# A graph layer's candidate bias: written under the sums by VectorE in place of a matmul

## What was changed

The matmul of the candidate's input bias leaves `input_gates`. In its place VectorE writes the left half of the bank ahead of the candidate's input sums: the count/count column times a bias that is spread over all partitions once before the loop (`b2_wide`), plus `n_wide`. ScalarE's copy is left with the right half only, and stands behind the gates' tanh in its list.

```diff
+            ones_r = tb("ones_r", [P, P], F32R)
+            b2_wide = tb("b2_wide", [P, D], F32)
...
+                    nc.vector.memset(ones_r[:, :].bitcast(F32), 1.0).then_inc(ones_made, 1)
...
-                        nc.tensor.matmul(b_n[c % 2][:, 0:D], bias_rows, gi_bias[:, 2 * D:3 * D], start=False, stop=False, skip_group_check=True)
+                        pe.wait_ge(S["in_put"], XS * u + (c + 1))
                         split_product(b_n[c % 2][:, 0:D], *mean_parts(c), wc, 2 * D, 3 * D, False, True, True).then_inc(S["n_done"], 1)
...
+                    pe.wait_ge(ones_made, 1)
+                    nc.tensor.matmul(b_pre[:, 0:D], ones_r[:, :], gi_bias[:, 2 * D:3 * D], start=True, stop=True).then_inc(wide_summed, 1)
+                    pe.wait_ge(wide_copied, 1)
...
                         if c >= 2:
-                            act.wait_ge(S["cand_in_done"], XS * u + (c - 1))
-                        nc.scalar.activation(b_n[c % 2][:, :], n_wide[:, :], ACT.Copy).then_inc(S["n_put"], 1)
+                            act.wait_ge(S["u_done"], XS * u + (c - 1))
+                        nc.scalar.activation(b_n[c % 2][:, D:2 * D], n_wide[:, D:2 * D], ACT.Copy).then_inc(S["n_put"], 1)
...
+                    act.wait_ge(wide_summed, 1)
+                    nc.scalar.activation(b2_wide[:, :], b_pre[:, 0:D], ACT.Copy).then_inc(wide_copied, 1)
                     with act.If(rounds["ACT"] <= FAST):
-                        run(act, ((-1, mean_high), (1, x_high), (1, copy_sel_t), (0, silu), (-5, second_norm), (2, widen_sel), (0, put_n), (-1, gates), (0, scale_sum), (-1, candidate)), -2, NT + 5)
+                        run(act, ((-1, mean_high), (1, x_high), (1, copy_sel_t), (0, silu), (-5, second_norm), (2, widen_sel), (-1, gates), (0, put_n), (0, scale_sum), (-1, candidate)), -2, NT + 5)
...
+                    def put_in(u, c):
+
+                        dve.wait_ge(S["mean_ready"], XS * u + (c + 1))
+                        dve.wait_ge(wide_copied, 1)
+                        dve.wait_ge(S["hn_done"], XS * u + (c + 1))
+                        if c >= 2:
+                            dve.wait_ge(S["cand_in_done"], XS * u + (c - 1))
+                        nc.vector.scalar_tensor_tensor(out=b_n[c % 2][:, 0:D], in0=b2_wide[:, :], scalar=mean[:, c % 2, D:D + 1], in1=n_wide[:, 0:D],
+                                                       op0=ALU.mult, op1=ALU.add).then_inc(S["in_put"], 1)
...
                         run(dve, ((-5, shift_row), (-4, residual_stats), (-1, mean_low), (-4, residual_stats_there),
-                                  (-2, gated_difference), (-4, residual_moments), (2, select), (-2, new_state), (1, x_low),
+                                  (-1, put_in), (-2, gated_difference), (-4, residual_moments), (2, select), (-2, new_state), (1, x_low),
```

More of the change, by code:

```diff
@@ L712, in build @@
             m_low = tb("m_low", [P, D], F32R)
+            ones_r = tb("ones_r", [P, P], F32R)
+            b2_wide = tb("b2_wide", [P, D], F32)
+            wide_summed = sem("wide_summed")
+            wide_copied = sem("wide_copied")
+            ones_made = sem("ones_made")
             b_rz = banks[0:2]
@@ L807, in _ @@
                         nc.vector.tensor_tensor(further_i[:, 1, :], more_f[:, 1, :], more_f[:, 0, :], ALU.subtract).then_inc(further_done, 1)
-            names = ("n_put slot_ready sel16_ready sel_ready selt_copied xt_done xh_done xl_done "
+            names = ("n_put in_put slot_ready sel16_ready sel_ready selt_copied xt_done xh_done xl_done "
                      "pre_done pre_ready sum_done inv_done mean_ready mt_done mh_done ml_done hn_done rz_done n_done "
@@ L1255, in _ @@
                     with dve.Else():
-                        in_turn(dve, (select, x_low, add_destinations, further, number, inverse, mean_low, reset_gate,
+                        in_turn(dve, (select, x_low, add_destinations, further, number, inverse, mean_low, put_in, reset_gate,
                                       candidate_input, gated_difference, new_state, state_stats, state_stats_there, apart, state_moments,
```

## The computation

```python
h = jnp.concatenate([x[row], x[col]], axis=-1)
msgs = jax.nn.silu(h @ W1.T + b1) @ W2.T + b2
agg = jax.ops.segment_sum(msgs, row, num_segments=n_nodes)
cnt = jax.ops.segment_sum(jnp.ones((row.shape[0], 1), x.dtype), row, num_segments=n_nodes)
agg = agg / (cnt + 1e-08)
gi = agg @ w_ih.T + b_ih
gh = x @ w_hh.T + b_hh
r = jax.nn.sigmoid(i_r + h_r)      # i_*, h_*: the thirds of gi and gh
z = jax.nn.sigmoid(i_z + h_z)
n = jnp.tanh(i_n + r * h_n)
x_new = (1.0 - z) * n + z * x
# inner layer norm with gamma and beta; then out = layernorm(x + that)
```

## Where the time went without the edit

| | before |
|---|---|
| time, median of 3 runs (lowest to highest) | 3385.95 us (3385.86 to 3385.99) |
| the profiled execution: its time / its span | 3385.89 us / 3384.2 us |
| PE busy | 3308.3 us (98%), 22,746 matmuls |
| PEld busy | 2970.7 us (88%) |
| DVE busy | 2963.7 us (88%), 10,198 instructions |
| ACT busy | 2364.6 us (70%) |
| POOL busy | 2622.2 us (77%) |
| the chain that ended last | PE 70% of the span |

### Its profile

One profiled execution on the slowest core, in us unless ns is written; L12 is line 12 of the kernel. 1 busy time (PEld: TensorE's weight loads), 2 busy tenths in 40 slices (PEclk: granted clock), 3 DMA queues, 4 the chain that ended last, 5 costly groups with the idle time before them and its releaser, 6 DMA issues.

```text
span 3384.2 us, 90152 instructions
## 1 busy us (share of the span) xinstructions
PE 3308.3 (98%) x22746; PEld 2970.7 (88%) x22747; DVE 2963.7 (88%) x10198; ACT 2364.6 (70%) x5982; POOL 2622.2 (77%) x3189
## 2 busy tenths in 40 slices
PE   6999999999899999999999999999999999999998
PEld 5888888888689998999999989998999999999997
DVE  5888888888679998999999989998999899999998
ACT  4666666666477777777777777777777777777776
POOL 3666666666678888888888888888888888888886
PEclk9999999999999999999999999999999999999999
DMA  5666666666534444444444434343443434434432
GB/s 171 240 239 235 241 234 242 230 241 236 193 112 130 124 127 124 127 129 124 128 126 127 129 122 129 124 127 123 128 128 124 129 125 128 129 124 127 129 123 89
DMA packets 271311, 517.69 MB, mean 153 GB/s; under 512 B 55335, under 2 KB 157767, under 8 KB 258857
## 3 DMA queue, kind: packets, MB, share of 16 engines
q1 hardware_dynamic: 214984, 414.38, 36.6%
q0 software_dynamic: 56288, 102.89, 9.8%
HBM read 311.44 MB, written 205.62 MB: 153 GB/s over the span
## 4 chain that ended last, share of the span: by engine, by line
PE 70%; issue 1%; POOL 1%; DVE 1%; ACT 0%; DMA 0%; SPq 0%; POOLq 0%; DVEq 0%; ACTq 0%
PE bank L932 48%; PE bank L989 4%; PE bank L967 3%; PE bank L966 3%; PE bank L981 3%; PE bank L976 3%; PE bank L995 3%; PE bank L919 2%; PE bank L998 1%; PE bank L921 1%; POOL sb_msg_l L1297 0%; POOL sb_got L1278 0%; DMA sb_part<-xa_rows 0%; POOL sb_rstd L1317 0%; DVE sb_stats L1160 0%
## 5 line engine op out<-in xcount | busy, mean ns | idle before, releaser
L1278 POOL DMA_INDIRECT sb_got<-xb_rows,sb_slot x782 | 796.2, 1018 | 145.7 <-issue 132.5
L630 POOL DMA_INDIRECT edge_table<-sb_pay,sb_index x586 | 575.6, 982 | 196.3 <-issue 189.3
L932 PE MATMUL bank<-sb_whh,sb_xh 128*128 128x512 f32 (+1 forms) x3128 | 707.7, 348 | 0.0
L932 PE MATMUL bank<-sb_wc,sb_mh 128*128 128x512 f32 (+1 forms) x3128 | 682.6, 340 | 0.0
L1297 POOL TENSOR_TENSOR sb_msg_l<-sb_msg,sb_msg_h 128x512 fp32r<-128x512 f32 x391 | 493.9, 1263 | 130.5 <-ACT sb_msg L1041 128.4
L932 PEld LDWEIGHTS bank<-sb_wc,sb_mh 128*128 128x128 f32 x3128 | 507.4, 188 | 89.9
L932 PEld LDWEIGHTS bank<-sb_whh,sb_xh 128*128 128x128 f32 x3128 | 480.0, 190 | 35.4
L1079 ACT ACTIVATE sb_mean<-bank,sb_inv 128x258 f32<-128x258 f32 x391 | 187.1, 478 | 426.4 <-DVE sb_inv L1176 426.4
L932 PE MATMUL bank<-sb_whh,sb_xl 128*128 128x512 f32 (+1 forms) x1564 | 403.9, 340 | 0.0
L932 PE MATMUL bank<-sb_wc,sb_ml 128*128 128x512 f32 (+1 forms) x1564 | 402.9, 338 | 0.0
L1291 POOL TENSOR_TENSOR sb_diff<-sb_xs,sb_cand 128x256 f32<-128x256 f32 x391 | 329.4, 842 | 60.7 <-ACT sb_cand L1072 47.9
(11 more groups left out here) (148 smaller groups left out, 9329.6 us busy)
## 6 DMA issues: line engine op xcount, KB each, us to landing
sb_part<-xa_rows SPq DMA_DIRECT2D x390, 256.0 KB, 2.7
xa_rows<-sb_parts SPq DMA_DIRECT2D x97, 1024.0 KB
sb_xs<-in_x_dram SPq DMA_DIRECT2D x390, 128.0 KB, 2.0
out_dram<-sb_out_sb SPq DMA_DIRECT2D x390, 128.0 KB, 1.9
sb_x<-in_x_dram SPq DMA_DIRECT2D x97, 512.0 KB
xb_rows<-sb_rows SPq DMA_DIRECT2D x97, 512.0 KB, 2.7
sb_got<-xb_rows,sb_slot POOLq DMA_INDIRECT x782
edge_table<-sb_pay,sb_index POOLq DMA_INDIRECT x586
```

The source lines that it names most:

```text
L630: pool.indirect_dma_start(table, bass.IndirectOffsetOnAxis(ap=index[:, c % 2, n:n + 1], axis=0), pay[:, c % 2, n:n + 1], None, bounds_chec ...
L932: mm = nc.tensor.matmul(bank, left(k), right[:, k, a:z], start=first and n == 0, stop=last and n == 5, skip_group_check=put)
L1278: pool.indirect_dma_start(got[:, c % 3, r * D:(r + 1) * D], None, xb_rows, bass.IndirectOffsetOnAxis(ap=slot[:, (c // GROUP) % 2, r, c % G ...
```

## Forecast, written ahead of the run

The prediction took TensorE to bound the loop: 3386 us, less 47 for the matmul, plus 1 for the matmul and copy ahead of the loop, plus 5 for new waits on TensorE, gave 3345 us, range 3336 to 3370 us.

## On the chip

Slower: a run takes 4.4% more time than it did.

| | before | after |
|---|---|---|
| time, median (lowest to highest) | 3385.97 us (3385.86 to 3386.38, 4 runs) | 3533.49 us (3532.02 to 3535.15, 4 runs) |
| the profiled execution: span | 3384.2 us | 3531.5 us |
| DVE busy | 88% | 93% |
| PE busy | 98% | 94% |

The changed kernel is slower: the ratio of after to before is 1.0436, 95% interval 1.0417 to 1.0454. That is 147.5 us more, where 41 us less were forecast.

The account below looks back on a forecast made before the run.

Parts of the forecast that it names:

- TensorE bounds the loop, and one matmul less a tile saves 47 us: Loop over 391 tiles: TensorE busy 697.18 of 700.00 us; dropping one of 41 matmuls saves 0.12 us a tile, 47 us.
- The operation costs VectorE 0.39 us: Added VectorE operation in each tile: 0.39 us from start to start, as the nearest in form, fitting 0.60 us idle.
- VectorE's load becomes about 6.02 us a tile, under TensorE's 6.11 us: Loop tile: with the added 0.39 us VectorE's load is about 6.02 us, against a TensorE load of 6.11 us.
- The operations after the tanh start no later than before: VectorE after the gates' tanh: the wait, 156.3 us in 2100 us, shrinks, so later operations should start no later.
- The strongest way to the other side, 3406 us: VectorE's path from sums to mean: 0.39 us falls whole on it, about 3406 us; slower by over 0.2% had chance 0.08.

## Looking back

### Why the prediction was wrong

The main cause of the 147.5 us: some of VectorE's operations are held until a large elementwise operation of GpSimd ends, and the added operation turns one short hold in three tiles into two long ones. The names in what follows: on VectorE the residual (writes `sb_o_sb`), the gated difference (`sb_zd`), the select (`sb_sel`, two operations a tile) and the new state (`sb_xn`); on GpSimd the difference of state and candidate (`sb_diff`) and the message operation (`sb_msg_l`). The added operation alone, with nothing else changed, took the kernel from 3386 to 3525 us. The changed kernel with GpSimd's difference of state and candidate cut to 2 columns of 256 took 3342 us, 191 us less, and no operation of VectorE was held in it.

- **"TensorE bounds the loop, and one matmul less a tile saves 47 us" was right for the kernel before.** With only the matmul left out it took 3341.8 us, 44.6 us less.
- **"The operation costs VectorE 0.39 us" was right.** From its start to the next one's are 0.39 to 0.40 us in each of 245 tiles with GpSimd's two large operations cut to 2 columns, and 0.43 us in the mean of the changed kernel. Its duration was 483 and 514 ns, and a like one took 481 ns before.
- **"VectorE's load becomes about 6.02 us a tile, under TensorE's 6.11 us" is the step that failed.** It is 6.46 us, and a tile takes 6.61 us. The durations of the other operations were taken over from before, but they depend on when they run. In the mean over all tiles the residual is 771 ns in place of 479 without holds, the gated difference 610 in place of 419, the two selects 330 each in place of 236, the new operation 514 in place of 483: 0.70 us a tile. Before, the same sum was 0.24 us (residual 637, selects 275). Then 5.64 + 0.39 + 0.46 = 6.49 us, close to 6.46. With GpSimd's two large operations narrowed, the same VectorE list came to 5.89 us, and the kernel to 3334 us.
- **"The operations after the tanh start no later than before" looked in the wrong place.** The tiles without a hold take 6.13 us in the mean, close to the 6.11 us forecast for TensorE. But the gated difference, the selects and the new state stand between the new operation and the tanh's reader. Before, in the tiles with a held residual, the gated difference started 0.70 to 0.82 us ahead of GpSimd's message operation and kept its duration. After, it starts 0.13 to 0.15 us ahead in those tiles, and either it is held to the end of that operation (by 1.21 us, 36 times in 227 tiles) or one select is, which starts behind it (by 0.85 us, 38 times).
- **"The strongest way to the other side, 3406 us" named VectorE's lateness, but priced it at 0.39 us.** A delay of 0.39 us that leads into a GpSimd operation costs what is left of that operation, up to 1.2 us, and this came in about one tile of three.
- **No row of GpSimd was read for the sum.** The sign was in the profile before: the residual's mean of 637 ns against 481 for an operation of the same form, `sb_g_sb`, which reads one input from a bank; and GpSimd's difference, which took 1.02 to 1.04 us where it started 0.05 or 0.06 us after the residual and 0.73 to 0.76 us in nearly all other tiles.

The Trainium skill says in "GPSIMD Engine Reference", section 1 Specifications, that GpSimd's SBUF interfaces are shared with VectorE, with contention for VectorE instructions in a 2-port performance mode or with two SBUF inputs. The traces agree: from 1200 to 2700 us of the kernel after, only the residual and the gated difference (two inputs in SBUF) and the select (fp16, all in SBUF) are ever stretched by over 0.25 us; the operations of equal size with an input in a bank keep means of 411 to 481 ns and take 0.48 us at most. In which mode the select runs is shown by no run here.

What stays open: what decides which of the two engines is held, and so why the residual is held in every third tile. The place of GpSimd's copy of the slots, which comes once in three tiles, is not the reason: with it moved in GpSimd's list the kernel took 3529 us, and the residual was still held in 76 of 227 tiles. Within one kernel the held tiles are mostly those in which the residual has the least lead over GpSimd's difference: after, 0.21 to 0.39 us in 75 of 76 held tiles and 0.45 to 0.71 us in 146 of 151 others; before, 0.01 to 0.10 us behind it in 80 held tiles and 0.05 us or more ahead in 161 others. But no distance holds for both kernels: before, a residual 0.36 us ahead of the difference was not held, and after, one 0.38 us ahead was. The tile not held before:

```profile
2322.80 0.48 DVE L1202 SCALAR_TENSOR_TENSOR sb_o_sb<-sb_g_sb,sb_rstd,sb_xbeta 128x256 f32<-128x256 f32 x1
```

```profile
2323.16 0.76 POOL L1291 TENSOR_TENSOR sb_diff<-sb_xs,sb_cand 128x256 f32<-128x256 f32 x1
```

Every third tile is no fixed rule either: with only the bias matmul left out of the kernel before, 42 of 245 residuals were held. The tiles' buffers also rotate by three, which was not tried apart. ScalarE's new order was not run alone; the operation alone came to 3525 us and the whole change to 3533 us, so all other parts together, the saved matmul among them, are worth 8 us for the worse while VectorE bounds.

### What to carry to other kernels

Before VectorE gets an operation, read its timeline beside GpSimd's: a VectorE operation of the kinds that were held here (two SBUF inputs, or fp16 within SBUF) that starts within a large elementwise operation of GpSimd, or up to about 0.4 us ahead of it, may take as long as the rest of that operation. A small lead is not enough: a residual 0.38 us ahead of GpSimd's difference was held to its end, and a gated difference 0.14 us ahead of the message operation was held in about half of the cases. A mean well above that of an equal form elsewhere (637 against 481 ns) says that such holds are already there. Idle time of VectorE (0.60 us a tile here) is room only if the operations behind the new one keep their distance from GpSimd's.

### What the runs showed of the hardware that was not expected

- A held VectorE operation ends 0.2 to 0.3 us after GpSimd's operation does, wherever it started: residuals that started 0.22 and 0.38 us ahead of the difference took 1.26 and 1.42 us, and both ended 0.29 us after it. That is a wait for the end of GpSimd's operation and not a slowdown in proportion. The gated difference took 1.63 us in place of 0.41.
- The earlier start in the trace does not decide who is held: in 75 of 76 held tiles the residual had started 0.21 to 0.39 us ahead of the difference, which still took 0.75 or 0.76 us.
- It goes the other way as well: before, where the residual was first by 0.05 or 0.06 us, GpSimd's difference took 1.02 to 1.04 us in place of 0.73 to 0.76, and where the new state was first by 0.09 us, its message operation took 1.37 in place of 1.19.
- GpSimd's indirect DMA instructions (about 1.0 us each) did not hold VectorE: the gated difference at 2314.66 took 0.41 us within one that ran from 2314.27 to 2315.24.
